# The first unit's softmax weighting on GpSimd in place of VectorE, in a one-core graph-attention layer

**Profiler page.** How to read it: one execution, slowest core, us unless ns; L and a number is a source line. 1 busy time by engine, 2 the same in 40 slices (tenths; PEclk the granted TensorE clock), 3 DMA queues, 4 the chain that set the end, 5 groups by cost and what they waited for, 6 DMA issues and landing times.

```text
span 660.9 us, 19885 instructions
## 1 busy us (share of the span) xinstructions
PE 629.9 (95%) x8228; PEld 443.0 (67%) x8228; DVE 501.4 (76%) x878; ACT 531.9 (80%) x841; POOL 514.6 (78%) x424
## 2 busy tenths in 40 slices
PE   5886799999999999999999999999999999999997
PEld 4654458675767758576776858577676767668665
DVE  5898998678888889788878888777785868777310
ACT  5677889878888889889898888887789697787661
POOL 2475599979888796988879798786798797776943
PEclk9997899999999999999999999999999999999999
DMA  7816141124532432324243233424514214421220
GB/s 197 272 21 96 25 89 44 35 70 50 144 58 74 96 73 54 79 67 83 71 95 79 55 80 76 74 67 82 65 28 82 70 33 83 58 73 34 65 64 33
DMA packets 129340, 49.52 MB, mean 75 GB/s; under 512 B 102016, under 2 KB 129024, under 8 KB 129280
## 3 DMA queue, kind: packets, MB, share of 16 engines
q1 hardware_dynamic: 128464, 47.87, 33.8%
q10 hardware_dynamic: 816, 0.79, 0.4%
HBM read 16.13 MB, written 8.39 MB: 37 GB/s over the span
## 4 chain that ended last, share of the span: by engine, by line
PE 44%; POOL 22%; issue 13%; DMA 8%; ACT 7%; SPq 4%; DVE 3%; POOLq 0%; ACTq 0%; DVEq 0%
PE flex L2033 24%; PE flex L2153 12%; POOL h_lo L579 6%; POOL p_lo L567 5%; DMA hid<-in_x 3%; PE mixed L2033 2%; DMA nT_lo<-n_lo 2%; POOL rstd L548 2%; DMA aT_lo<-a_lo 2%; POOL v_lo L562 2%; POOL hid L557 2%; PE logit L2113 2%; ACT nrm L1005 1%; POOL var_eps L546 1%; POOL minus_mean L545 1%
## 5 line engine op out<-in xcount | busy, mean ns | idle before, releaser
L567 POOL TENSOR_TENSOR p_lo<-p,p_hi 128x1024 f16<-128x1024 f32 x64 | 140.8, 2203 | 57.7 <-ACT p_hi L1040 57.6
L579 POOL TENSOR_TENSOR h_lo<-h,h_hi 128x512 f16<-128x512 f32 x128 | 148.7, 1183 | 38.8 <-ACT h_hi L1050 37.8
L2153 PE MATMUL flex<-wf_hi,h_hi 128*128 128x256 f16 x512 | 139.7, 273 | 1.8 <-POOL h_lo L579 1.8
L2153 PE MATMUL flex<-wf_hi,h_lo 128*128 128x256 f16 x512 | 139.5, 273 | 0.0
L2153 PE MATMUL flex<-wf_lo,h_hi 128*128 128x256 f16 x512 | 139.5, 273 | 0.0
L1046 ACT ACTIVATE h<-flex,bias_folded 128x512 f32<-128x512 f32 x128 | 87.5, 687 | 33.1 <-PE flex L2033 25.7
L2033 PE MATMUL flex<-nT_hi,wf_hi 128*128 128x512 f16 x256 | 97.2, 380 | 2.6 <-DMA nT_lo<-n_lo 1.6
L2033 PE MATMUL flex<-nT_hi,wf_lo 128*128 128x512 f16 x256 | 97.0, 379 | 0.0
L2033 PE MATMUL flex<-nT_lo,wf_hi 128*128 128x512 f16 x256 | 97.0, 379 | 0.0
L3041 DVE TENSOR_TENSOR e<-logit,adjT 128x1024 f32<-128x1024 f32 x64 | 76.7, 1214 | 11.1 <-PE logit L2113 11.1
L3046 DVE TENSOR_TENSOR p<-e,weight 128x1024 f32<-128x1024 f32 x64 | 82.7, 1307 | 2.8 <-ACT e L1037 2.6
(11 more groups left out here) (123 smaller groups left out, 1611.9 us busy)
## 6 DMA issues: line engine op xcount, KB each, us to landing
hid<-in_x SPq DMA_DIRECT2D x16, 512.0 KB, 4.0
out<-hid SPq DMA_DIRECT2D x32, 256.0 KB, 2.5
adj_sb<-in_adj SPq DMA_DIRECT2D x16, 256.0 KB, 3.1
h_hi<-in_L_gnn_Wf SPq DMA_DIRECT2D x1, 1024.0 KB, 9.3
h_lo<-in_L_gnn_Wf SPq DMA_DIRECT2D x1, 1024.0 KB, 11.8
aT_hi<-a_hi SPq DMA_TRANSPOSE x32, 2.4
aT_lo<-a_lo SPq DMA_TRANSPOSE x32, 2.4
nT_hi<-n_hi SPq DMA_TRANSPOSE x30, 3.3
```

The lines of the kernel that those rows point to most:

```text
L567: pool.tensor_tensor(p_lo[s][:, :], p32[s][:, :], p_hi[s][:, :], ALU.subtract).then_inc(p_lo_ready, 1)
L579: pool.tensor_tensor(h_lo[:, f, :], h32[:, f % 4, :], h_hi[:, f, :], ALU.subtract).then_inc(h_lo_pool, 1)
L2153: mm = pe.matmul(dst[:, jj * D:(jj + 1) * D], lhs, rhs, start=(f == 0 and n == 0), stop=(f == FC - 1 and n == 2))
```

**Starting point.**

| what | value |
|---|---|
| median of three runs | 660.38 us |
| the profiled execution's own time | 662.74 us |
| its span in the profile | 660.9 us |
| TensorE busy | 629.9 us (95%) |
| ScalarE busy | 531.9 us (80%) |
| GpSimd busy | 514.6 us (78%) |
| VectorE busy | 501.4 us (76%) |
| mean granted TensorE clock | 0.989 |

**Task.**

```python
normed = _layernorm(hidden, g1, b1)
q, k, v = heads(normed @ Wq + bq), heads(normed @ Wk + bk), heads(normed @ Wv + bv)
logits = jnp.einsum('bhnd,bhmd->bhnm', q, k) / math.sqrt(Hd)
logits = logits + (2.0 * adj - 1.0)
weights = jax.nn.softmax(logits, axis=-1)
weights = weights * (0.25 + 0.75 * adj)
weights = weights / jnp.maximum(weights.sum(axis=-1, keepdims=True), 1e-06)
attended = jnp.einsum('bhnm,bhmd->bhnd', weights, v)
hidden = hidden + attended @ Wo + bo
h2 = _layernorm(hidden, g2, b2)
ff = jax.nn.gelu(h2 @ Wf1 + bf1, approximate=False) @ Wf2 + bf2
return hidden + ff
```

**Change tried.** GpSimd gets a function `weighted` and calls it for the four windows of unit 0; VectorE's list loses its four calls, and starts at unit 1. ScalarE waits on a new semaphore, `p_made_pool`, for those windows, and its counts of `p_ready` start with unit 1. Beside that the lists of all five engines are put in a new order in the opening and in the closing, with other choices of the three flex banks; the loop's lists keep their order but for the order of two waits and one wait added on GpSimd. The diff has some 3,700 lines; this is its core, GpSimd's first unit, the SyncE and VectorE lists beside it, and ScalarE's and TensorE's calls.

```diff
+            def weighted(u, j):
+                pool.tensor_tensor(p32[j % 2][:, :].rearrange("p (h q) -> p h q", q=P),
+                                   e32[j][:, :].rearrange("p (h q) -> p h q", q=P),
+                                   weight[:, j, :].unsqueeze(1).to_broadcast([P, H, P]), ALU.mult).then_inc(p_made_pool, 1)
...
                 pool.wait_ge(val_hi, 1)
                 val_lo_part(0, 0)
+                pool.wait_ge(exp_ready, 1)
+                weighted(0, 0)
+                pool.wait_ge(exp_ready, 2)
+                weighted(0, 1)
+                pool.wait_ge(p_hi_ready, 1)
                 p_lo_part(0, 0)
                 pool.wait_ge(p_hi_ready, 2)
                 p_lo_part(0, 1)
-                pool.wait_ge(val_hi, 2)
                 val_lo_part(0, 1)
-                pool.wait_ge(norm_hi_ready[0], 3)
-                norm_lo(0, 2, 0)
+                pool.wait_ge(exp_ready, 3)
+                pool.wait_ge(p_lo_ready, 1)
+                weighted(0, 2)
+                pool.wait_ge(exp_ready, 4)
+                pool.wait_ge(p_lo_ready, 2)
+                weighted(0, 3)
                 pool.wait_ge(p_hi_ready, 3)
                 p_lo_part(0, 2)
                 pool.wait_ge(p_hi_ready, 4)
                 p_lo_part(0, 3)
                 pool.wait_ge(att_T_hi, 1)
                 att_lo(0, 0)
-                pool.wait_ge(moments[0], 4)
+                norm_lo(0, 2, 0)
+                val_lo_part(1, 0)
                 inv_std(0, 3)
```

SyncE, the opening:

```diff
-                sp.wait_ge(adj_T, 1)
-                load_adj(1)
                 sp.wait_ge(x_loaded, 48)
                 load_x(3)
-                sp.wait_ge(x_loaded, 64)
-                load_x(4)
...
                 norm_T(0, 1, 1)
+                load_adj(1)
+                sp.wait_ge(att_T_hi, 1)
+                sp.nop(nofuse=True)
+                att_T(0, 0, 0)
+                sp.wait_ge(att_lo_pool, 1)
+                sp.nop(nofuse=True)
+                att_T(0, 0, 1)
+                sp.wait_ge(norm_lo_pool[0], 2)
+                sp.nop(nofuse=True)
+                norm_T(0, 2, 1)
+                load_adj(2)
+                load_x(4)
+                norm_T(0, 2, 0)
...
                 sp.wait_ge(x_loaded, 80)
                 load_x(5)
-                sp.wait_ge(val, 4)
-                sp.nop(nofuse=True)
-                norm_T(0, 2, 0)
...
                 sp.wait_ge(x_loaded, 96)
                 load_x(6)
-                load_adj(2)
-                sp.wait_ge(att_T_hi, 1)
-                sp.nop(nofuse=True)
-                att_T(0, 0, 0)
-                sp.wait_ge(att_lo_pool, 1)
-                sp.nop(nofuse=True)
-                att_T(0, 0, 1)
```

VectorE, ScalarE and TensorE:

```diff
                 add_adjacency(0, 0)
                 add_adjacency(0, 1)
-                dve.wait_ge(exp_ready, 1)
-                weighted(0, 0)
-                dve.wait_ge(exp_ready, 2)
-                weighted(0, 1)
                 dve.wait_ge(rough_done, 2)
                 maximum(0, 1)
...
-                weighted(0, 2)
                 dve.wait_ge(mixed_done, 2)
                 denominator(0, 1)
-                dve.wait_ge(exp_ready, 4)
-                weighted(0, 3)
...
-                act.wait_ge(p_ready, 1)
+                act.wait_ge(p_made_pool, 1)
                 p_hi_part(0, 0)
...
-                project(0, 0, flex[2])
-                pe.wait_ge(nT_ready[0][0], 32)
-                pe.wait_ge(nT_ready[0][1], 32)
-                qk_piece(2, 0, flex[1])
+                project(0, 0, flex[0])
                 pe.wait_ge(shift_ready, 4)
                 shift_transposes(1, 1)
                 pe.wait_ge(shift_rows_ready, 4)
                 logits(1, 1)
+                pe.wait_ge(nT_ready[0][1], 32)
+                pe.wait_ge(nT_ready[0][0], 32)
+                qk_piece(2, 0, flex[2])
+                qk_piece(2, 1, flex[1])
```

More of the change, by code:

```diff
@@ L307, in opening @@
                 att_T(2, 0, 1)
+                att_T(2, 0, 0)
+                sp.wait_ge(out_ready, 1)
+                store(0, 0)
+                sp.wait_ge(att_T_hi, 6)
+                sp.nop(nofuse=True)
+                att_T(2, 1, 0)
                 sp.wait_ge(att_lo_ready, 3)
@@ L321, in opening @@
                 norm_T(1, 2, 0)
+                sp.wait_ge(x_loaded, 128)
+                load_x(8)
+                store(0, 1)
                 sp.wait_ge(att_T_hi, 7)
@@ L402, in closing @@
                 att_T(11, 0, 0)
+                sp.wait_ge(val, 26)
+                sp.nop(nofuse=True)
+                norm_T(0, 13, 0)
+                sp.wait_ge(adj_T, 13)
+                load_adj(13)
                 sp.wait_ge(att_lo_pool, 12)
@@ L461, in closing @@
                 att_T(13, 0, 1)
+                sp.wait_ge(att_T_hi, 28)
+                sp.nop(nofuse=True)
+                att_T(13, 1, 0)
                 sp.wait_ge(att_lo_ready, 14)
@@ L488, in closing @@
                 att_T(14, 0, 1)
+                att_T(14, 0, 0)
+                sp.wait_ge(att_T_hi, 30)
+                sp.nop(nofuse=True)
+                att_T(14, 1, 0)
                 sp.wait_ge(att_lo_ready, 15)
@@ L504, in closing @@
                 att_T(15, 0, 1)
+                store(12, 0)
+                store(12, 1)
+                store(13, 0)
                 sp.wait_ge(att_T_hi, 32)
@@ L1132, in opening @@
                 exp_of(1, 1)
+                act.wait_ge(shift_T, 4)
+                rows_of_shift(1, 1)
+                act.wait_ge(p_ready, 1)
+                p_hi_part(1, 0)
+                act.wait_ge(p_ready, 2)
+                p_hi_part(1, 1)
                 act.wait_ge(offset_ready[0], 4)
@@ L1157, in opening @@
                 table_of(ACT.Gelu)
+                act.wait_ge(adj_T, 3)
+                adj_scaled(2, flex[0])
+                act.wait_ge(qk, 11)
+                qk_hi_part(2, 2, flex[1])
                 act.wait_ge(qk, 12)
-                qk_hi_part(2, 3, flex[0])
+                qk_hi_part(2, 3, flex[2])
                 act.wait_ge(offset_ready[1], 1)
@@ L1813, in closing @@
                 att_hi(13, 1)
+                act.wait_ge(ff1_done, 103)
+                act.wait_ge(h_lo_pool, 99)
+                gelu(12, 6, flex[1])
+                h_hi_part(12, 4)
+                norm_hi(0, 15, 1)
                 act.wait_ge(gelu_done, 102)
                 h_hi_part(12, 5)
+                act.wait_ge(gelu_done, 103)
+                h_hi_part(12, 6)
                 act.wait_ge(ff1_done, 104)
@@ L1872, in closing @@
                 act.wait_ge(ff1_done, 108)
-                gelu(13, 3, flex[1])
+                gelu(13, 3, flex[2])
+                act.wait_ge(shift_T, 31)
+                rows_of_shift(15, 0)
+                adj_weight(15, flex[0])
+                act.wait_ge(ff1_done, 109)
+                act.wait_ge(h_lo_pool, 105)
+                gelu(13, 4, flex[0])
                 act.wait_ge(att_ready, 60)
@@ L2200, in opening @@
                 logits(0, 1)
+                shift_in_ff1_bias(3)
+                val_piece(1, 0, flex[0])
+                pe.wait_ge(val_sum, 2)
+                qk_piece(1, 1, flex[1])
                 pe.wait_ge(f1_bias_ready, 1)
@@ L2255, in opening @@
                 mix_values(1, 1)
+                pe.wait_ge(qk_lo, 11)
+                val_piece(2, 0, flex[1])
+                pe.wait_ge(qk_hi, 12)
+                rough_logits(2, 0)
+                pe.wait_ge(qk_lo, 12)
                 pe.wait_ge(normed[1], 2)
                 norm_transposes(1, 0, 0, flex[2])
-                pe.wait_ge(adj_loaded, 48)
-                adj_transposes(2, flex[1])
-                pe.wait_ge(qk_lo, 12)
+                pe.wait_ge(weight_ready, 3)
                 norm_transposes(1, 0, 1, flex[0])
-                pe.wait_ge(norm_pe_lo[1], 1)
-                val_piece(2, 0, flex[2])
                 pe.wait_ge(norm_pe_lo[1], 2)
-                pe.wait_ge(weight_ready, 3)
-                ff1_piece(0, 0, flex[1])
+                ff1_piece(0, 0, flex[0])
+                ff1_piece(0, 1, flex[2])
+                pe.wait_ge(shift_ready, 5)
+                shift_transposes(2, 0)
+                pe.wait_ge(gelu_done, 1)
+                ff1_piece(0, 2, flex[0])
+                pe.wait_ge(shift_rows_ready, 5)
+                logits(2, 0)
                 pe.wait_ge(att_ready, 6)
@@ L2326, in opening @@
                 ff2_piece(0, 0, 3, flex[2])
+                pe.wait_ge(qk_lo, 16)
+                ff2_piece(0, 1, 0, flex[1])
+                pe.wait_ge(shift_ready, 7)
+                shift_transposes(3, 0)
+                ff2_piece(0, 1, 1, flex[1])
                 pe.wait_ge(att_ready, 9)
@@ L2337, in opening @@
                 ff2_piece(0, 1, 3, flex[1])
+                pe.wait_ge(att_ready, 10)
+                pe.wait_ge(p_lo_ready, 11)
+                mix_values(2, 2)
+                pe.wait_ge(logit_moved, 14)
+                rough_logits(3, 1)
                 pe.wait_ge(weight_ready, 4)
```

(132 more changed lines are left out.)

1633 lines of the change are left out of this document (779 added, 854 removed).

**Estimate beforehand.** TensorE was taken to bound the kernel, so gains could come only from the ends. Freed VectorE time 2.4 us plus transfer 2.5 us, less about 2 us for the late transpose: 2.9 us off 660.4, so 657.5 us, range 651.5 to 662.5.

**Outcome.** Change in run time: +1.4%.

| | before | after |
|---|---|---|
| median, us | 661.02 (4 runs, 660.0 to 662.46) | 669.64 (4 runs, 668.52 to 674.41) |
| span of the profiled execution, us | 660.9 | 672.6 |
| its own time, us | 662.74 | 674.41 |
| mean granted TensorE clock in it | 0.989 | 0.981 |

The change makes the kernel slower: the ratio is 1.0144, with a 95% interval of 1.0098 to 1.0190 (the two medians alone give 1.0130). The profiled execution of after is the longest of its runs; the spans of all six that have one go from 666.7 to 672.6 us, so the 11.7 us between the two traces is some 3 us more than lies between the medians.

The account below looks back on a forecast made before the run.

Parts of the forecast that it names:

- zero for the closing: In the closing: the new order of the lists changes the time by zero, within 1.5 us either way.
- The move of the weighting: In the opening: four weightings, 4.7 us in all, leave VectorE; GpSimd gets some 8.5 us more work.
- the second maximum: In the opening: VectorE starts it 2.4 us sooner, counted as a gain of 2.4 us.
- The low half of unit 0's attention: In the opening: it ends near 50 us, as before, though GpSimd's second pair queues behind the weighting.
- The transfer of the first attention transpose: Ahead of the first projection: its low half, 5.12 us before, lands in about half that time, saving some 2.5 us.
- The give-back: In the opening: TensorE waits near 58 us for unit 2's late normalised transpose, costing about 2 us.
- The way that the prediction named to the other side: GpSimd's weighting takes 3 us or more, the attention's low half passes 53 us, the opening ends 3.5 us later: 664 us.

**Why the prediction was wrong.**

The prediction was 657.5 us, 651.5 to 662.5, faster; the change measured 669.64 us, 8.6 us slower than the 661.02 us before.

The main cause is the closing. The prediction said that it counted zero for the closing, within 1.5 us, and this is the step that failed. One instruction in the loop, GpSimd's last low half in the feed-forward part of unit 8, serves as a mark: from it to the end it is 257.9 us before and 263.9 us after. With the closing's lists put back alone the changed kernel took 664.19 us, 5.45 less than the 669.64 us, and with the changed closing alone the old kernel took 666.33 us instead of 661.69. Of the 6.0 us, 5.0 are idle time of TensorE, at full clock in both kernels. The profile of before did not speak for zero: between 300 and 560 us TensorE had 0.8 us of idle time, so a new order there could hardly gain anything and could well lose. In the changed kernel TensorE waits three times, 3.5 us in all, for the low transpose of an attention output, because SyncE's one list issues a norm transpose, a load and three stores ahead of those transposes. With these put behind them, all three waits went, and the stretch to the end fell from 263.7 to 259.4 us; the median fell less, from 666.33 to 664.66, so some 3 us of the closing's loss stay without a shown cause.

The move of the weighting was sized about right, and its gain was not there. The prediction took 2.11 us for a weighting on GpSimd; it takes 2.35, so 9.4 us in all instead of 8.5. VectorE does start the second maximum sooner, by 2.0 us (30.06 against 32.09) where 2.4 were forecast. But this gain was booked straight into the sum, as if VectorE alone held the opening. With the move alone, all other lists as before, the kernel took 662.67 us against 661.39, ratio 1.0022 (1.0003 to 1.0042): 1.3 us slower.

The rest of the loss, some 2.8 us, is the opening's: with the closing put back the kernel took 664.19 us against 661.39. Up to the mark TensorE ran the same 5077 matmuls before and after. It was busy for 378.6 us and then for 384.7, and idle for 24.4 and then for 24.0. So all of the 5.65 us by which the mark came later in the traces is time at a lower clock, a term that the prediction left out of its sum, and none is added waiting. The move alone does not bring it: with it TensorE was busy for 379.4 us up to the mark. Which of the other changed orders does is not shown; two loads that take part are told of below.

The low half of unit 0's attention was forecast to end near 50 us and ended at 53.5. GpSimd waited for ScalarE inside its chain, 1.82, 1.41 and 1.09 us for exponentials and high halves, and the sum had counted GpSimd's own work only. TensorE ran at half its clock in much of that time. The stretch from 29.6 to 43.3 us (length, busy us of PE, its weight load PEld, DVE, ACT and POOL, then the granted clock, DMA share and GB/s):

```profile
29.60:43.30 13.70, 12.24 (x190) 7.33 (x189) 12.37 (x20) 11.00 (x18) 7.66 (x6) 0.88 0.28 73
```

```profile
29.60:43.30 13.70, 12.41 (x131) 7.60 (x124) 8.84 (x16) 7.32 (x12) 11.88 (x6) 0.50 0.12 30
```

The first line is before, the second after: about as much busy time, but 131 matmuls instead of 190, at a granted clock of 0.50, the lower of the two levels, instead of 0.88. How deep it falls there differs between executions: another with the same opening had 0.75.

The transfer of the first attention transpose did get shorter, as forecast: the projection starts 2.9 us after its issue (53.57 to 56.52) and not 5.3 (50.95 to 56.20). It was issued 2.6 us later, so the projection starts no sooner. The transpose of unit 2 that the prediction had waiting near 58 us landed at 64.4, after 6.60 us, and TensorE idled 3.62 us for it. The give-back was named and sized at 2 us; it was too small in this execution, and with the same opening in another the wait was 1.4 us. With the two loads put behind this transpose (and the closing as before) the kernel took 661.54 us, against 664.19 with them ahead. The opening's loss of 2.8 us is gone with that. The traces do not show it going by the wait: in the two TensorE is idle for 1.6 us longer up to the mark with the loads behind, and busy for 4.4 us less, and the mean granted clock over all runs is 0.992 against 0.985. How the order of two loads acts on the clock stays open; 2.0 us of the 2.8 between these two traces are there before the loads are issued, and no run held the clock fixed.

The way that the prediction named to the other side, a GpSimd weighting of 3 us or more with the attention's low half past 53 us, came true in its second half only, and would have given 664 us. The changed opening with the old closing measured 664.19, but that it agrees is chance: the weighting took 2.35 us, and the time went by the clock. Nor does taking the move back help this opening: with the weighting on VectorE again, in the places chosen for it, the kernel took 668.86 us.

**What to carry to other kernels.**

When a change rewrites the order of whole lists, cost every stretch that it touches, also the one that the title does not speak of: a stretch where the fullest engine has no idle time and runs at full clock has nothing to gain from a new order, and can lose. Take one instruction in an unchanged loop as a mark, and read the time to it and from it; that splits opening from closing without a further run. Then compare the busiest engine's busy and idle time on either side of it: with the same count of instructions, more idle time is waiting and more busy time is the clock. On a list that issues all transfers, the transposes that the fullest engine waits for next go ahead of loads and stores that nobody waits for.

**What the runs showed of the hardware.**

A GpSimd weighting, a multiplication of two float32 operands of 1024 elements in each partition, took 2.35 us each of four times, and VectorE's took 1.18 to 1.38 us in the first 120 us of the kernel before. The Trainium skill, "GPSIMD Engine Reference", section 3 "Performance versus the Vector engine", puts a two-input elementwise operation at about twice VectorE's time; this trace agrees (2.35 over 1.22, the median in the opening, is 1.9).

TensorE's clock can be halved for long stretches of the opening though the engine's records show it busy. In the changed kernel it fell at 29.6 us and stayed at 0.50 for 13.7 us. What TensorE did just before:

```profile
25.93 0.85 PE L2123 MATMUL logit<-qT,kT 32*128 32x128 f16 x48
26.71 2.84 PE L2031 MATMUL mixed<-ln_cols,h_hi 128*128 128x1 f32 x24
29.49 0.53 PE L2103 MATMUL logit<-kT,qT 32*128 32x128 f16 x16
```

24 matmuls of a single column fill 2.84 us there. The old kernel has such a group too (27.84 to 30.58); its clock was at 0.50 from 32 to 35 us and then back at full. With the weighting alone moved the same group stands at 28.01 to 30.75, and the clock stayed at 1.00 until 46 us, so the group alone does not bring the fall. Two profiles with the same changed opening had 0.50 and 0.75 from 29.6 to 43.3 us, so the clock differs between executions of the same lists, and with it the mark in the loop (408.7 and 405.2 us). The Trainium skill, "TensorE: Matmul & The Clock Gate", section "HAM oscillation — how this bites in real kernels", tells of a kernel whose clock falls again in every wait for a transfer. The trace of before agrees at one place: the clock is at 0.50 from 54 to 56 us, inside the 3.66 us that TensorE waits for the first attention transpose. The fall at 29.6 us is not of that kind, as it follows matmuls that are busy by the records.

A DMA transpose of the attention output landed in 2.4 us (the median of 32) and one of the normalised input in 3.3 us (of 30). One of the first kind took 5.12 us behind loads of x and of the adjacency before the change, and one of the second took 6.60 us behind such loads after it. SyncE's own time for issuing one transpose was 1.2 to 1.3 us in most rows, and 0.4 to 0.6 us for a load or a store, so what stands ahead of a transpose on its list delays it by that much.
